# A two-layer graph network: the matrix of preceding equal edges made from PSUM in four operations, not from two SBUF tiles in one

**Profiler page.** The page is one execution under the profiler, slowest core; times in us unless marked ns, Lnnn a source line. Parts: engine busy times, 40 slices in busy tenths (PEclk is TensorE's granted clock), DMA queues, the critical chain, the costliest instruction groups (busy, mean ns, idle before and its releaser), DMA issues. The chain is left out here.

```text
span 3488.2 us, 112174 instructions
## 1 busy us (share of the span) xinstructions
PE 2819.7 (81%) x41360; PEld 2035.1 (58%) x41360; DVE 2901.1 (83%) x7825; ACT 2684.3 (77%) x6427; POOL 2577.1 (74%) x2030
## 2 busy tenths in 40 slices
PE   3799989899898988888886677778787877785776
PEld 2577777777777777767774334434443444343665
DVE  6688888888888888878884688888888888886998
ACT  4688888888888888878884677777777777775776
POOL 7777777787777777777773687888888888886332
PEclk9899999999999999999997899999999999998888
DMA  8644444444444444444443333333333333333787
GB/s 264 182 87 87 82 85 85 85 86 83 85 85 85 86 87 85 80 80 84 85 78 53 77 40 40 41 41 41 41 41 41 40 41 41 41 40 44 258 297 270
DMA packets 356661, 311.77 MB, mean 89 GB/s; under 512 B 61885, under 2 KB 315602, under 8 KB 355897
## 3 DMA queue, kind: packets, MB, share of 16 engines
q0 software_dynamic: 150528, 128.58, 26.2%
q1 hardware_dynamic: 203054, 180.37, 17.2%
q10 hardware_dynamic: 2954, 1.61, 0.2%
HBM read 156.06 MB, written 128.47 MB: 82 GB/s over the span
## 5 line engine op out<-in xcount | busy, mean ns | idle before, releaser
L504 POOL DMA_INDIRECT hg<-in_x,gather_idx x784 | 808.3, 1031 | 238.9 <-issue 237.4
L1496 PE MATMUL psum<-w_rel,hTs 128*128 128x512 f32 x784 | 400.0, 635 | 134.4 <-DVE own_sc L956 100.2
L1496 PE MATMUL psum<-w_rel,hTd 128*128 128x512 f32 x784 | 401.6, 636 | 119.9 <-DVE own_sc L956 90.6
L537 POOL DMA_INDIRECT hg<-x,g_idx x392 | 391.6, 999 | 130.1 <-issue 130.1
L1136 ACT COPY k_blk<-psum 32x1024 f32<-32x1024 f32 x392 | 393.6, 1004 | 73.2 <-PE psum L1330 62.0
L1123 ACT COPY a_blk<-a_turned 32x1024 f32<-32x1024 f32 x392 | 409.0, 1043 | 9.6
L1496 PEld LDWEIGHTS psum<-w_rel,hTs 128*128 128x128 f32 x784 | 137.3, 195 | 319.4 <-DVE own_sc L956 140.4
L1496 PEld LDWEIGHTS psum<-w_rel,hTd 128*128 128x128 f32 x784 | 137.2, 195 | 303.9 <-DVE own_sc L956 131.8
L1380 PE MATMUL psum<-a_blk,vT 128*32 128x128 f32 x6272 | 194.5, 276 | 126.9 <-issue 126.8
L1202 ACT ACTIVATE deviation<-mv,eps_col 128x4 f32<-128x4 f32 x98 | 29.2, 298 | 328.6 <-DVE mv L885 328.6
L1380 PEld LDWEIGHTS psum<-a_blk,vT 128*32 128x32 f32 x6272 | 170.7, 111 | 147.3 <-issue 147.3
(11 more groups left out here) (213 smaller groups left out, 8700.6 us busy)
## 6 DMA issues: line engine op xcount, KB each, us to landing
m_dense<-m_strip SPq DMA_DIRECT2D x1568, 32.0 KB
agg<-b_self SPq DMA_DIRECT2D x98, 256.0 KB
x<-in_x SPq DMA_DIRECT2D x20, 1250.0 KB
hg<-in_x,gather_idx POOLq DMA_INDIRECT x784
k_blk<-x SPq DMA_DIRECT2D x28, 448.0 KB, 3.8
a_blk<-x SPq DMA_DIRECT2D x28, 448.0 KB, 3.9
hg<-x,g_idx POOLq DMA_INDIRECT x392
own_sc<-agg SPq DMA_DIRECT2D x14, 448.0 KB, 4.5
```

What stands on the lines that cost most here:

```text
L504: nc.gpsimd.indirect_dma_start(hg[:, 2 * J * v + s, :], None, x, bass.IndirectOffsetOnAxis(ap=gather_idx[:, b, s:s + 1], axis=0)).then_inc ...
L537: nc.gpsimd.indirect_dma_start(hg[:, J * q + j, :], None, x1, bass.IndirectOffsetOnAxis(ap=g_idx[:, J * q + j:J * q + j + 1], axis=0)).the ...
L1496: last = nc.tensor.matmul(y[:, 512 * a:512 * (a + 1)], r_T[u][:, P * j:P * (j + 1)], w_rel[:, 4 * a:4 * (a + 1), :].rearrange("p r o -> p ...
```

**Old kernel.**

| what | value |
|---|---|
| time, median of 3 runs | 3487.73 us (3484.83 to 3492.42) |
| the profiled execution: own time, span | 3490.35 us, 3488.2 us |
| granted TensorE clock, whole span | 0.953 |
| busy share of the span: PE, DVE, ACT, POOL | 81%, 83%, 77%, 74% |
| busy us between 200 and 1800 us: PE, DVE, ACT, POOL | 1429.85, 1365.78, 1376.09, 1263.23 |
| instructions of POOL in that stretch | 1005 |
| longest waits of DVE there | 65.3 us for PE ahead of `q_tok` (L784), 48.0 us for gathers ahead of the row statistics (L723), 37.2 us "issue" ahead of `edge_p` (L805) |
| longest wait of PE there | 114.5 us in 87 times, "issue", ahead of the messages (L1380) |
| mean time of the scatters' four groups there (L520) | 1706, 1656, 1654, 1677 ns |

**Task.**

```python
def _L0_gnn_ref(node_features, edges, edge_types, Wq, bq, Wk, bk, Wv, bv, edge_emb, Wo, bo):
    Q = (node_features @ Wq.T + bq).reshape(-1, NUM_HEADS, HEAD_DIM)      # 8 heads of 32
    K = (node_features @ Wk.T + bk).reshape(-1, NUM_HEADS, HEAD_DIM)
    V = (node_features @ Wv.T + bv).reshape(-1, NUM_HEADS, HEAD_DIM)
    scores = jnp.einsum('ehd,egd->ehg', Q[src], K[tgt]) * scale           # head against head, per edge
    attn = jax.nn.softmax(scores, axis=-1)
    msg = jnp.einsum('ehg,egd->ehd', attn, V[tgt]).reshape(-1, HIDDEN_DIM)
    msg = msg + edge_emb[edge_types]
    out_e = msg @ Wo.T + bo
    return jax.ops.segment_sum(out_e, src, num_segments=N_NODES)

def _L1_gnn_ref(x, weight, self_loop_weight, bias, edge_index, edge_type, num_entities):
    hr = jnp.einsum('nd,rdo->rno', x, weight)                             # 8 relations
    msg = hr[edge_type, src]
    agg = jax.ops.segment_sum(msg, dst, num_segments=num_entities)
    return jax.nn.relu(agg + x @ self_loop_weight + bias)

h = jnp.maximum(_layernorm(x, axis=-1), 0.0)
x = x + _L0_gnn_ref(h, ...)
h = jnp.maximum(_layernorm(x, axis=-1), 0.0)
x = x + _L1_gnn_ref(h, ...)
```

**Modification.**

`earlier` was the product of `same` (SBUF) and the mask `lower` (SBUF, spread over the four groups), one VectorE operation of 128 x 512 after a wait for `same`. It is now made by four operations of 128 x 128, one for each group: each reads the spread keys from PSUM once more, compares them with the group's own key (a scalar per partition) and multiplies by `lower`. They stand ahead of `type_hot` instead of behind it, and the wait for `same` is gone. The product of the second edge stage (in `rel_repeats`) stays as it was.

```diff
--- before.py
+++ after.py
@@ -816,13 +816,14 @@
                 nc.vector.tensor_tensor(same[:], ps_a[:, 0:512].rearrange("p (j e) -> p j e", j=J),
                                         edge_f[:, 0:J].unsqueeze(2).to_broadcast([P, J, P]), ALU.is_equal
                                         ).then_inc(same_ready, 1)
+                for j in range(J):
+                    last = nc.vector.scalar_tensor_tensor(earlier[:, j, :], ps_a[:, P * j:P * (j + 1)],
+                                                          edge_f[:, j:j + 1], lower[:], ALU.is_equal, ALU.mult)
+                last.then_inc(earlier_ready, 1)
                 if is_past(b, 1):
                     dve.wait_ge(o_psum, b)
                 nc.vector.tensor_scalar(type_hot[:], ps_a[0:TR, 512:1024], type_of_row[:], None, ALU.is_equal
                                         ).then_inc(hot_ready, 1)
-                dve.wait_ge(same_ready, b + 1)
-                nc.vector.tensor_tensor(earlier[:], same[:], lower[:].unsqueeze(1).to_broadcast([P, J, P]), ALU.mult
-                                        ).then_inc(earlier_ready, 1)
                 dve.wait_ge(earlier_ready, b + 1)
                 nc.vector.tensor_reduce(count[:], earlier[:], AX.X, ALU.add).then_inc(count_ready, 1)
                 dve.wait_ge(count_ready, b + 1)
```

**Outcome.** The edit hardly moved the run time (-0.37%).

| | before | after |
|---|---|---|
| time, median of 18 runs each | 3490.91 us | 3478.93 us |
| lowest to highest | 3483.7 to 3503.26 us | 3469.93 to 3491.64 us |
| ratio, with its 95% interval | | 0.9963 [0.995, 0.9975] |
| first scatter to last gather of the first edge stage, traced execution | 128.3 to 1819.0: 1690.7 us | 131.8 to 1800.5: 1668.7 us |
| GpSimd instructions between 200 and 1800 us | 1005 | 1020 |

The change makes the kernel 0.37% faster, 12.9 us (3490.91 x 0.0037). The traced execution of after is the longest of its 18 runs (3491.64 us), so its whole span says nothing; the two traces are compared in the first edge stage, where the code differs.

What follows compares the result with a forecast made beforehand. The prediction took GpSimd's in-order queue to bound the first edge stage; 98 rounds x 0.15 to 0.25 us gave 15 to 25 us off, VectorE's added time mostly absorbed, hence 3472 us, range 3450 to 3497 us.

Steps and rivals of the forecast that it cites:

- GpSimd's queue sets the pace of the first edge stage: First edge stage, 98 rounds near 17.7 us: GpSimd's in-order queue sets the pace, busy 1263 us between 200 and 1800 us.
- The old product costs GpSimd time, the new operations don't: First edge stage: a gather needing 0.95 to 0.99 us alone took 1.79 us beside `earlier`; removing it saves 15 to 25 us.
- The reason given: VectorE products beside GpSimd: two SBUF inputs slow a gather to 1.79 us; with one PSUM input a scatter kept 1.62 us.
- The share of `earlier`: Part of GpSimd's loss per first-stage round put down to the product `earlier`: 0.15 to 0.25 us.
- The whole loss: GpSimd's gathers and scatters in a first-stage round: 8 x 0.07 + 4 x 0.05 = 0.76 us lost beside VectorE products.
- The square rule: Splits GpSimd's loss among SBUF products by squared duration: `a_tok` 1.23 us, `earlier` 0.67 us, two of 0.42 us.
- VectorE's added time is mostly absorbed: First edge stage: VectorE gets some 0.35 us more a round, `type_hot` comes about 1.0 us later; idle time absorbs most.
- TensorE's 1.3 us ahead of the messages: First edge stage: TensorE stands 1.3 us ahead of the messages waiting for ScalarE, slack that helps absorb the later `type_hot`.
- The sum: First edge stage: 98 rounds x 0.15 to 0.25 us = 15 to 25 us off, most added VectorE time being absorbed.
- The rival: VectorE's 0.35 us makes the queries-to-turned-sources loop overtake GpSimd: up to 0.2 us a round, about 3508 us; chance of slower 0.18.
- The loop's slack of 0.3 us: First edge stage, loop from the queries to the turned sources: about 0.3 us of slack before VectorE's added time counts.

**Why the prediction was right in direction and, partly by luck, in size, and where its steps were off.**

The main cause: in the kernel before, the product `earlier` of two SBUF tiles stood in VectorE's queue with its wait already met while `type_hot` ran, and held GpSimd's gathers and scatters up to its end, 34.0 us in 1600 us of the first edge stage, where GpSimd sets the pace. The change puts operations in its place that don't hold GpSimd up; their longer time on VectorE took back about half of what this could give (0.37% measured, 0.71% with the product left out). That cause is shown by one edit that touches nothing else: with the product made to wait for `type_hot`, the operation right ahead of it, the kernel took 3475.7 us instead of 3499.23 us (0.9935, interval 0.9922 to 0.9948), and the hold-ups that end with it fell to 4.8 us.

- **GpSimd's queue sets the pace of the first edge stage: right.** Between 200 and 1800 us it had next to no wait for another engine, and the time followed the hold-ups: with the product left out 0.9929, with it cut into four short ones at its old place, which raised those that end with it to 44.9 us, 1.0049. (A round of the stage took 18.4 us on average, not 17.7 us; nothing hangs on it.)
- **The old product costs GpSimd time, the new operations don't: right.** The mean gather fell from 1037 to 1018 ns, and no hold-up ended with the new operations.
- **The reason given, that an operation with two SBUF inputs holds GpSimd and one with a PSUM input doesn't: right in kind, but it doesn't give the price.** The plain product, moved ahead of `type_hot`, held GpSimd 16.7 us from SBUF and not at all from PSUM. The change's own four operations, fed from SBUF, held a gather or scatter that started 0.06 to 0.20 us into one of them 0.11 us on average, fed from PSUM 0.02 us; but each let GpSimd go by its own end, so from SBUF they cost it some 4 us in 1600 us, and the kernel took the same time as the change (0.9963 both). The Trainium skill, on the page "SBUF — State Buffer", section "Who interferes with whom", has it that a VectorE instruction with two SBUF inputs contends with a GpSimd instruction that reads SBUF. The traces agree, with up to 1.05 us for one gather by the old product and up to 0.19 us by the four operations.
- **The share of `earlier`, 0.15 to 0.25 us a round by the square of its duration (the rule itself gives 0.15): undersized.** The whole loss was sized well (0.76 us a round forecast; 62.4 us over 87 rounds are 0.72 us), but 34.0 us of it, 0.39 us a round, belonged to `earlier`. The square rule counts only what starts under the operation. `earlier` also held what started up to 0.48 us before it, under `type_hot`; `a_tok`, which waits for the operation right ahead of it, held nothing that started in the last 0.15 us before it (0.01 us) and 0.77 us of what started in its first 0.15 us.
- **VectorE's added time is mostly absorbed: wrong by about as much on the other side.** The four operations take 1.12 us against 0.67 us, 0.45 us more (four at the forecast 0.27 us are 0.41 us more, not the 0.35 us that was added), and `type_hot` came later, as forecast. The idle time was there, even more than said: VectorE stood idle 2.7 us a round (1600 less 1365.78 us over 87 rounds), not 1.9 us; that TensorE's 1.3 us ahead of the messages are a wait for ScalarE, the profile doesn't show. With both inputs in SBUF and at the same place, four operations gave 0.9963 (0.9949 to 0.9978) and one product 0.9929 (0.9915 to 0.9943), though that one still held GpSimd 16.7 us. So they give back some 0.34%, 12 us (by the two intervals roughly 5 to 19 us; the two kernels differ in the form of the operation, too). Where it is lost is shown only in part: GpSimd waited 10.3 us for ScalarE's summed tiles between 200 and 1800 us, which it never did before, but it also waited 8.3 us for VectorE's `s_rows` where the product only waits for `type_hot`, a kernel that is faster than the change.
- **The sum.** With the product left out the kernel gained 25 us (0.71%); less the 12 us that the four operations give back this is 13 us, and 12.9 us were measured; with the 12 us so loosely known, that the sum meets to a fraction of a us is chance. The forecast of 15 to 25 us off lies a little above the 12.9 us and came near by luck: a gain that was too small met a price that was taken as nearly nothing. The rival, in which VectorE's longer round overtakes GpSimd and the kernel ends slower, did come about in part: in some rounds GpSimd had to wait, not in enough of them. The loop's slack of 0.3 us, on which that rival rests, no run measured.

What stays open: what it is in the chip that a queued product claims, and why a row of four tensor_tensor operations from two SBUF tiles holds GpSimd to the end of the row, while a row of four scalar_tensor_tensor operations lets it in after each. In both rows the second to the fourth wait for nothing; but the rows stood at different places and ran at a different pace (a new operation every 0.20 us and every 0.27 us), and no run here separates these from the form of the operation. The new operations weren't tried at the old place behind `type_hot`, where the scores would overwrite the PSUM tile that they read.

**What to carry to other kernels.**

Where GpSimd's indirect DMAs set the pace, read the mean time of one against its shortest, and look at which VectorE operation the long ones end with: the excess is what that operation costs GpSimd, whatever VectorE's own load. How much of it the kernel gains depends on what replaces the operation. In this kernel a tensor_tensor of two SBUF tiles was cheapest for GpSimd when it waited for the operation right ahead of it; one that stood ready in the queue also cost GpSimd the last 0.5 us ahead of it, and a row of such products cost it the whole row. A one-line change of the wait, or moving the product, was worth more here (0.65% and 0.71%) than feeding it from PSUM in four pieces (0.37%).

**What the runs showed of the hardware that had not been expected.**

- A VectorE product of two SBUF tiles whose wait is met holds GpSimd's indirect DMAs that start in the last 0.48 us ahead of it, under the operation before it: 0.82 us on average for those that start 0.15 to 0.30 us into that operation, and 0.01 us when the product waits for that operation.
- Cut into four operations of 128 x 128 (0.88 us in all), it holds GpSimd to the end of the fourth: 1.05 us on average for those that start 0.30 to 0.45 us into the operation ahead.
- Four scalar_tensor_tensor operations of 128 x 128 from two SBUF tiles hold a gather or scatter only to about 0.1 us before the end of the one that it starts under: 0.19 us at most, and 0.02 us with one input in PSUM.
- A semaphore wait on the operation right ahead cost VectorE about 0.1 us a round (the product starts 0.03 us after its predecessor's end instead of 0.07 us before it) and made the kernel 0.65% faster.
